# A four-layer macaron block on one core: tiles without loops, one wait per step operation, the transposed state in the down bank, moved VectorE slots

## The diff under test

The loop over iterations 4 to 29 is gone on all engines, and all 32 tiles are written out. Of the step operations, h_lo on VectorE waits for HF alone and the early matmul on TensorE for h_near alone; each waited for guess as well before. The state of a tile is transposed into the down bank DN instead of T. On VectorE the operations of several slots are later or earlier by one slot, and with them one root on GpSimd, one tanh on ScalarE and the window product on TensorE. The functions called `turn` put the fill of a slot ahead of the step of the next one in the text; the order of instructions on an engine is the same.

```diff
 TAIL_DELAY = 6
...
-            with sp.Fori(FIRST_LOOP, END_LOOP, 2) as r:
-                iteration(r, 0)
-                iteration(r + 1, 1)
-            for r in range(END_LOOP, TILES):
+            for r in range(2, TILES):
                 iteration(r, r % 2)
             for r, stage, k in after_recurrence():
                 moves(r, r % 2, k, stage)
...
-                if k == 21 and pre:
+                if k == 22 and pre:
                     root(ln_r[:], ln_mv[:, 2:3], p_mhalf[:], "lnve", "lnr", n_pre)
                 if k == 22 and isinstance(r, int) and r == 0:
                     bias_parts()
...
-                if k == 20 and traj:
+                if k == 21 and traj:
                     after(act, "dots", n_b)
                     nc.scalar.activation(th[:], A[0:GUIDES, 0:P], ACT.Tanh).then_inc(S["th"], 1)
                 if k == 25 and pre:
...
-            def iteration(r, par, rnn=True):
-                for k in range(STEPS):
-                    if rnn:
-                        step(r, par, k)
-                    fill(r, par, k)
-                    if rnn and k + 1 < STEPS:
-                        foresee(r, par, k + 1)
-                    elif not (isinstance(r, int) and r + 1 == TILES) and k + 1 == STEPS:
-                        foresee(r + 1, 1 - par, 0)
+            def turn(r, par, k):
+                fill(r, par, k)
+                n, side = (r, par) if k + 1 < STEPS else (r + 1, 1 - par)
+                if not isinstance(n, int) or 0 <= n < TILES:
+                    foresee(n, side, (k + 1) % STEPS)
+                    step(n, side, (k + 1) % STEPS)
 
             act.wait_ge(S["ones"], 1)
...
             for r, stage, k in after_recurrence():
                 fill(r, r % 2, k, stage)
 
...
-                dve.wait_ge(guess_ready, r * STEPS + (k + 1))
                 dve.wait_ge(h_ready, r * STEPS + (k + 1))
                 nc.vector.tensor_tensor(h_lo[par][:, cols], HF[:, cols], guess[par][:, cols],
                                         ALU.subtract).then_inc(hlo_ready, 1)
...
-                        nc.vector.tensor_tensor(x2[pa][:], T, x1[pa][:], ALU.add).then_inc(S["x2"], 1)
+                        nc.vector.tensor_tensor(x2[pa][:], DN[:, 0:P], x1[pa][:], ALU.add).then_inc(S["x2"], 1)
                     if pre:
                         add_eps(fp["mv"], "premv", "preve", n_pre)
                 if k == 2:
...
-                if k == 3:
                     if last:
                         after(dve, "win", n_c)
                         e_col = 1 if isinstance(r, int) and r == 3 else 0
                         nc.vector.tensor_tensor(wden[:], A[:, D:D + 1], weps[:, e_col:e_col + 1],
                                                 ALU.max).then_inc(S["wden"], 1)
-                    if first:
-                        add_eps(fa["mv"], "postmv", "postve", n_a)
+                if k == 3:
                     if pre:
                         ffn_den("pre", n_pre)
+                    if first:
+                        add_eps(fa["mv"], "postmv", "postve", n_a)
                     if last:
                         after(dve, "wden", n_c)
                         nc.vector.reciprocal(wrec[:], wden[:]).then_inc(S["wrec"], 1)
...
-                if k == 18:
-                    if traj:
-                        low(u_lo[:], T, u_hi[:], "uhi", "ulo", n_b)
-                    if pre:
-                        out_den("pre", n_pre)
+                if k == 18 and traj:
+                    low(u_lo[:], T, u_hi[:], "uhi", "ulo", n_b)
                 if k == 19 and pre:
+                    out_den("pre", n_pre)
                     out_scale("pre", n_pre)
+                if k == 20 and pre:
                     ffn_out("pre", n_pre, x1[1 - par][:], tile_of(r + 1))
-                if k == 20 and pre:
-                    after(dve, "prey", n_pre)
-                    stats(ln_bn[:], x1[1 - par][:], "lnbn")
-                    aggr(ln_mv[:, 0:2], ln_bn[:], "lnbn", "lnmv", n_pre)
                 if k == 21:
                     if pre:
-                        add_eps(ln_mv, "lnmv", "lnve", n_pre)
+                        after(dve, "prey", n_pre)
+                        stats(ln_bn[:], x1[1 - par][:], "lnbn")
                     if traj:
                         after(dve, "th", n_b)
                         nc.vector.tensor_scalar(omt[:], th[:], -1.0, 1.0, ALU.mult, ALU.add).then_inc(S["omt"], 1)
+                    if pre:
+                        aggr(ln_mv[:, 0:2], ln_bn[:], "lnbn", "lnmv", n_pre)
+                if k == 22 and pre:
+                    add_eps(ln_mv, "lnmv", "lnve", n_pre)
                 if k in (22, 24) and traj:
                     half = (k - 22) // 2
                     c = slice(half * P // 2, (half + 1) * P // 2)
...
-            def iteration(r, par, rnn=True):
-                for k in range(STEPS):
-                    if rnn:
-                        step(r, par, k)
-                    if isinstance(r, int) and r == -1:
-                        first_tile(k)
-                    if isinstance(r, int) and r == 0:
-                        prepare_guides(k)
-                    fill(r, par, k)
+            def turn(r, par, k):
+                if isinstance(r, int) and r == -1:
+                    first_tile(k)
+                if isinstance(r, int) and r == 0:
+                    prepare_guides(k)
+                fill(r, par, k)
+                n, side = (r, par) if k + 1 < STEPS else (r + 1, 1 - par)
+                if not isinstance(n, int) or 0 <= n < TILES:
+                    step(n, side, (k + 1) % STEPS)
 
             def sum_weights(loaded, i):
 
...
-                pe.wait_ge(guess_ready, r * STEPS + k)
                 pe.wait_ge(near_ready, r * STEPS + k)
                 mm(ZP[:, cols], wh_low[:], h_near[side][:, last], False, True).then_inc(zp_ready, 1)
                 for part in (2, 1, 0):
...
-                    if isinstance(r, int) and r == 1:
-                        pe.wait_ge(S["gprep"], 17)
-                    free([("v", r - 2), ("xnlo", r + 1), ("ulo", r - 2), ("posta_lo", r - 1)])
+                    free([("posty", r - 1), ("prey", r + 1)])
                     if isinstance(r, int):
                         after(pe, "hlo", r * STEPS)
-                    mm(T, guess[pa][:], id16[:], True, False)
-                    mm(T, h_lo[pa][:], id16[:], False, True).then_inc(S["hT"], 1)
-                if k == 2 and last:
+                    mm(DN[:, 0:P], guess[pa][:], id16[:], True, False)
+                    mm(DN[:, 0:P], h_lo[pa][:], id16[:], False, True).then_inc(S["hT"], 1)
+                if k == 1 and last:
                     after(pe, "vlo", r - 2)
-                    free([("x2", r)])
                     whole = isinstance(r, int) and r == 3
                     mm(A, wmats[:, 4 if whole else 0, :], v_hi[pc][:], True, False)
                     done = mm(A, wmats[:, 5 if whole else 1, :], v_lo[pc][:], False, whole)
...
+                    if isinstance(r, int) and r == 1:
+                        pe.wait_ge(S["gprep"], 17)
                     transpose(F["pre"]["xs"][:], "prexs", "prexsT", r + 2,
-                              [("x5", r - 2), ("x2", r), ("xnlo", r + 1), ("ulo", r - 2)])
+                              [("x5", r - 2), ("v", r - 2), ("xnlo", r + 1), ("ulo", r - 2)])
                 if k == 7 and first:
                     transpose(F["post"]["xs"][:], "postxs", "postxsT", r,
-                              [("prea_lo", r + 2), ("x5", r - 2), ("x2", r), ("ulo", r - 2)])
+                              [("prea_lo", r + 2), ("x5", r - 2), ("ulo", r - 2)])
...
                 if k == 7 and pre:
                     for i in (0, 1):
                         up("pre", r + 2, i, [("postg", r - 1)])
@@ -1019,7 +992,7 @@
                         up("post", r, i, [("preg", r + 2)])
                 if k == 12 and pre:
                     for i in range(4):
-                        down("pre", r + 2, i, [("posty", r - 1)])
+                        down("pre", r + 2, i, [("x2", r), ("posty", r - 1)])
                 if k == 13 and first:
                     for i in range(4, 8):
                         up("post", r, i, [("preg", r + 2)])
@@ -1031,7 +1004,7 @@
                     gram("pre", 2 * k - 29)
                 if k == 17 and traj:
                     transpose(unit[:], "unit", "unitT", r - 1,
-                              [("posta_lo", r), ("prea_lo", r + 2), ("x5", r - 2), ("x2", r)])
+                              [("posta_lo", r), ("prea_lo", r + 2), ("x5", r - 2)])
                 if k == 19 and traj:
                     free([("x5", r - 2)])
                     after(pe, "ulo", r - 1)
```

More of the change, by code:

```diff
@@ L41 @@
 TAIL_DELAY = 6
-FIRST_LOOP, END_LOOP = 4, 30
 def build(nc, x, wup_t, wdown_t, wi_t, wh_t, b_i, b_h, guides, ln_g, ln_b, ident32, ident16, diag_mask,
@@ L262, in iteration @@
                     moves(r, par, k)
-            for r in range(2, FIRST_LOOP):
```

(46 more changed lines are left out.)

## The computation

```python
x = L0_attn_x                                   # (4, 1024, 128) float32
x = x + 0.5 * _L0_ffn_ref(_layernorm(x), w_up, w_down)      # "pre": ternary FFN, 128 -> 512 -> 128
x = x + _L0_attn_ref(_layernorm(x), Wi, bi, Wh, bh)         # recurrence
x = x + 0.5 * _L0_ffn_ref(_layernorm(x), w_up, w_down)      # "post": ternary FFN
x = x + 0.5 * _L1_ffn_ref(_layernorm(x), ...)   # see below
x = x + _L1_attn_ref(_layernorm(x), guidance)   # windows of 8 differences, softmax over 64 guides
x = x + 0.5 * _L1_ffn_ref(_layernorm(x), ...)

def _L0_attn_ref(x, Wi, bi, Wh, bh):            # 4 sequences, 1024 steps
    xi = jnp.einsum('btd,hd->bth', x, Wi) + bi
    def step(h, xt):
        h_new = jnp.tanh(xt + h @ Wh.T + bh)
        return (h_new, h_new)
    _, hs = jax.lax.scan(step, h0, jnp.swapaxes(xi, 0, 1))
    return jnp.swapaxes(hs, 0, 1)

def _L0_ffn_ref(x, w_up, w_down):
    h = jax.nn.gelu(_ternary_linear(x, w_up), approximate=False)
    return _ternary_linear(h, w_down)
```

## Where the time went without the edit

| what | value |
|---|---|
| time, median of 3 runs | 831.22 us (829.32 to 832.07) |
| the profiled execution | 829.44 us |
| its span | 827.1 us |
| instructions in it | 27910 |
| TensorE matmuls busy | 586.6 us, 71% |
| TensorE weight loads busy | 384.9 us, 47% |
| VectorE busy | 557.8 us, 67% |
| ScalarE busy | 502.6 us, 61% |
| GpSimd busy | 326.3 us, 39% |
| DMA packets of instructions | 79 on one queue, 15 on another |

### Its profile

How to read it: one execution, slowest core, us unless ns; L and a number is a source line. 1 busy time by engine, 2 the same in 40 slices (tenths; PEclk the granted TensorE clock), 3 DMA queues, 4 the chain that set the end, 5 groups by cost and what they waited for, 6 DMA issues and landing times. The chain is left out here.

```text
span 827.1 us, 27910 instructions
## 1 busy us (share of the span) xinstructions
PE 586.6 (71%) x7139; PEld 384.9 (47%) x7139; DVE 557.8 (67%) x3208; ACT 502.6 (61%) x3650; POOL 326.3 (39%) x595
## 2 busy tenths in 40 slices
PE   3677777677776768867677886767777676888631
PEld 2445455455454445544454554545455454555420
DVE  5446777667676767767676776777677676677664
ACT  1566666566665656666566676656666565676621
POOL 1324434344443334444333444434344343444342
DMA  6000000000000000000000000000000000000000
GB/s 168 2 2 6 9 8 6 6 7 7 8 7 5 6 5 7 7 8 7 5 4 8 7 7 8 7 2 7 7 7 7 8 4 4 7 7 9 9 6 10
DMA packets 15570, 8.57 MB, mean 10 GB/s; under 512 B 1330, under 2 KB 15348, under 8 KB 15476
## 3 DMA queue, kind: packets, MB, share of 16 engines
q1 hardware_dynamic: 15476, 7.67, 3.3%
HBM read 3.48 MB, written 2.10 MB: 7 GB/s over the span
## 5 line engine op out<-in xcount | busy, mean ns | idle before, releaser
L402 ACT ACTIVATE guess<-ZP 128x4 f16<-128x4 f32 x1024 | 176.4, 172 | 206.4 <-PE ZP L882 189.3
L495 DVE TENSOR_TENSOR h_lo<-HF,guess 128x4 f16<-128x4 f32 x1024 | 164.7, 161 | 195.0 <-ACT HF L395 130.3
L882 PE MATMUL ZP<-h_near,wh_low 128*128 128x4 f16 x1023 | 168.2, 164 | 155.5 <-ACT h_near L396 148.5
L882 PEld LDWEIGHTS ZP<-h_near,wh_low 128*128 128x128 f16 x1023 | 106.1, 104 | 341.1 <-ACT guess L402 264.4
L882 PE MATMUL Z<-guess,wh_parts 128*128 128x4 f16 x3069 | 226.5, 167 | 0.0
L882 PE MATMUL Z<-h_lo,wh_low 128*128 128x4 f16 x1023 | 179.1, 175 | 33.8 <-DVE h_lo L495 32.5
L395 ACT ACTIVATE HF<-Z 128x4 f32<-128x4 f32 x1024 | 162.0, 158 | 41.7 <-PE Z L882 37.6
L396 ACT ACTIVATE h_near<-Z 128x4 f16<-128x4 f32 x1024 | 173.5, 169 | 0.0
L882 PEld LDWEIGHTS Z<-guess,wh_parts 128*128 128x128 bf16 x3069 | 161.5, 105 | 0.0
L882 PEld LDWEIGHTS Z<-h_lo,wh_low 128*128 128x128 f16 x1023 | 105.5, 103 | 38.1 <-DVE h_lo L495 37.1
L316 POOL TENSOR_TENSOR n_r<-n_mv,p_mhalf 128x1 f32<-128x1 f32 x64 | 34.8, 544 | 149.2 <-DVE n_mv L515 149.2
(11 more groups left out here) (194 smaller groups left out, 1382.5 us busy)
## 6 DMA issues: line engine op xcount, KB each, us to landing
result<-X SPq DMA_DIRECT2D x32, 64.0 KB, 1.6
emb_before<-emb SPq DMA_DIRECT2D x32, 62.0 KB
X<-x SPq DMA_DIRECT2D x3, 512.0 KB, 6.7
emb_before<-emb SPq DMA_DIRECT2D x32, 2.0 KB
X<-x SPq DMA_DIRECT2D x1, 448.0 KB, 3.6
w<-w_up_t SPq DMA_DIRECT2D x1, 256.0 KB, 2.9
w<-w_down_t SPq DMA_DIRECT2D x1, 256.0 KB, 3.3
wmats<-window_mats SPq DMA_DIRECT2D x1, 192.0 KB, 4.4
```

The source lines that it names most:

```text
L402: nc.scalar.activation(guess[par][:, cols], ZP[:, cols], ACT.Tanh).then_inc(guess_ready, 1)
L495: nc.vector.tensor_tensor(h_lo[par][:, cols], HF[:, cols], guess[par][:, cols], ALU.subtract).then_inc(hlo_ready, 1)
L882: return nc.tensor.matmul(dst, stationary, moving, start=start, stop=stop, skip_group_check=True)
```

## On the chip

Change in run time: -10.9%.

| | before | after |
|---|---|---|
| time, median | 831.43 us (829.32 to 832.07) | 740.28 us (739.27 to 741.09) |
| span of the profiled execution | 827.1 us | 737.5 us |
| instructions in it | 27910 | 23013 |
| TensorE matmuls busy | 586.6 us | 565.2 us |
| VectorE busy | 557.8 us | 546.4 us |

The ratio after to before is 0.8907, with a 95% interval of 0.8887 to 0.8926: 91 us less, where 41 were forecast.

The account below looks back on a forecast made before the run. The prediction took the recurrence, 1,024 successive steps of 0.70 us (717 us), to set the end. From 831.2 us it took 36 for the loop's back edge and 5 for moved slots and down bank: 790 us, range 783 to 799.

Parts of the forecast that it names:

- The dropped waits had been met already, so they give little: In each step's operations: guess ends before HF and h_near, so dropping the waits for guess gives little; no size given.
- The ring HF, h_lo, Z, HF turns in 0.70 us: In the recurrence: this chain sets each step's pace at 0.70 us, 717 us over 1,024 steps.
- The loop's turns cost 36 us: At the loop's back edge: 2.4 to 2.75 us lost at each of 13 turns, taken as 36 us.
- Straight code costs nothing in itself: In the written-out tiles: no wait of a back edge's size is expected there, so writing out adds no time.
- the other outcome that the prediction named: In the 26 newly straight tiles: instruction stalls of 2.75 us each, 72 us, giving about 867 us; chance of slower 0.04.
- The moved slots and the state in the down bank give 5 us: In the steps: these moves work on the other 15 us of lost time and win 5 us.
- The late wait that was expected for the new place of the norm's root: At the moved root of the norm: one late wait was expected, with no size given.

## Looking back

### Why the prediction was wrong

The prediction was 790 us, with 799 and 783 as bounds, and the kernel took 740.28 us. The direction was right. The main cause of the gain is one that it had put at next to nothing: the two waits for guess that each step lost. With both put back in the changed kernel it took 800.9 us, so they are worth 60.6 of the 91 us; with these two lines dropped from the kernel before and nothing else changed, it took 737.24 us, 95 us less. (In a step ScalarE makes guess, a first guess of the new state, and then the state itself, HF in fp32 and h_near in fp16; VectorE forms h_lo from HF and guess; TensorE multiplies h_near into ZP, from which the next guess comes, and h_lo into Z, from which the next HF comes.)

**"The dropped waits had been met already, so they give little."** This is the step that failed. They had indeed been met: guess ends before HF and h_near. But an operation with two waits is two instructions, and in the old order the late wait, for HF or for h_near, was the instruction of its own, while the early one rode on the operation. The operation then starts later after the release: h_lo 0.26 us behind HF instead of 0.19, ZP 0.31 us behind h_near instead of 0.22. The trace of the kernel before shows the way on VectorE: the separate wait is recorded 37 ns after HF has ended, lasts 21 ns, and h_lo starts 45 ns behind it (medians), 103 ns in all; in the changed kernel h_lo starts 32 ns after the end of HF. With both waits kept in the changed kernel and only their order turned, the step was 0.63 to 0.64 us instead of 0.70 and the kernel took 746.25 us. So 54.7 us hang on the order and 6.0 on there being a second instruction. The Trainium skill, in the page "Perfetto Trace Analysis", section "Per-instruction lifecycle: what the profiler-reported window actually captures", lets the wait of a VectorE or ScalarE operation pass in a queue beside the sequencer, after decoding, while a sequencer-only instruction keeps the sequencer until it has waited, and only then is the next one decoded; the 0.07 us of VectorE in these traces agree with that. That it is the decoding that takes the time was not measured by itself.

**"The ring HF, h_lo, Z, HF turns in 0.70 us."** The reading was right, but the ring was taken as made of fixed hand-overs, and it was not the only one. A second ring runs from h_near over ZP and, in TensorE's order, the matmul on h_lo to the next tanh. Each has a late wait of its own. With VectorE's wait alone in the changed kernel the step was 0.70 us (795.21 us in all); with TensorE's wait alone in the kernel with the loop it was 0.69 us. Dropping one wait alone shortens the step by 0.01 us at most, so a look at the step with one wait gone would have missed the effect.

**"The loop's turns cost 36 us."** With the waits as they were, writing the loop out alone won 36.4 us (832.33 to 795.97). The size was met partly by luck. The prediction counted 13 stalls; the 13 turns have 12 returns, and their stalls were 31 us over the median step. The rest came from other slow steps, less a median step that grew from 0.700 to 0.706 us. And it was no property of loops: it went with a VectorE body of 353 instructions, whose kernel loaded 79 packets on one instruction queue over the run, against 17 with a body of 289. The kernel that only lost the two waits keeps its loop, has no stall at the turns and took 737.24 us. With VectorE's wait alone dropped from the kernel before, the stalls and the packets went as well, and the kernel took 776.11 us though TensorE kept both its waits. Turning the order of the waits left the body at 353 and the stalls at 2.75 us, with 780.95 us. That VectorE waits for instructions there is a reading of the packets, which come and go with the stalls. So the two parts of the change overlap: the dropped waits would have freed the loop too. Where between 289 and 353 instructions the stall sets in, and whether the place of the body in the program counts, was not tried; nor was a body with 64 instructions more of another kind, so that it is their number and not that they are waits is not shown.

The Trainium skill, in the page "Advanced Engine Details and Errata", section "ISA Cache", gives an engine other than TensorE 32 KB for instructions. The fetching at every turn looks like a limit of that kind, but that size doesn't explain it here: putting back VectorE's 1,024 waits in the written-out kernel raised that queue's packets from 64 to 72, of 8.2 KB each, which makes about 64 bytes an instruction, so by this estimate the body of 353 is 22.6 KB and the one of 289 is 18.5 KB, both under 32 KB. The runs don't show what decides between them.

**"Straight code costs nothing in itself."** Nearly. No tile that was written out has a stall like that of a turn, so the other outcome that the prediction named, 867 us with such a stall in every newly straight tile, did not come. Written out with two waits per step operation, the kernel had in most tiles one step of 0.9 to 1.1 us, three to four steps earlier in each tile, and a median step of 0.706 us where the loop had 0.700, 6 us over all the steps. The whole change with one wait per operation has only 9 steps over 0.8 us.

**"The moved slots and the state in the down bank give 5 us."** The sign was wrong: with the old waits and no loop, the kernel took 795.97 us with the slots and the bank as before and 800.9 us with them changed, 4.9 us more. The late wait that was expected for the new place of the norm's root did not come: VectorE waited for that root 0.8 us in all, where it had waited 0.7. At the shorter step the slots and the bank were not measured apart from the loop: the whole change took 740.28 us (ratio 0.8907, 0.8887 to 0.8926), the dropped waits alone 737.24 us (0.8858, 0.8843 to 0.8873), so writing the loop out and moving slots and bank together bring nothing then, and cost about 3 us, with intervals that don't meet. Which of the moves costs was not tried.

The sum, with the waits of the changed kernel taken last: 36.4 us from the loop, minus 4.9 for slots and bank, plus 60.6 for the waits, 92 us beside the 91 measured. These are differences of neighbouring kernels, so they have to add up; the split holds for this order alone. Taken first, the waits bring all of it, 95 us.

### What to carry to other kernels

Where a short step is repeated a thousand times, look at which wait rides on each operation: let it be the one that is met last (here the one written first), and drop the ones that another wait implies, as HF's implies guess's, since ScalarE makes guess before HF. A sign of a wrong order is an operation that the list of waits says was released by something long done, or by issue, though it needs something later; here TensorE's weight load showed it (268.4 us put down to guess) and VectorE's h_lo did not. Before a loop is written out, count the instructions of its body on each engine and the packets on the instruction queues: the body that went with more packets at every turn stalled its engine for 2.5 to 2.8 us here, and 64 fewer instructions cured it as well as unrolling did.

### What the runs showed of the hardware that was not expected

- The place of a late wait is worth 0.07 us on VectorE (0.26 against 0.19 us from the start of HF to that of h_lo) and 0.09 us on TensorE (0.31 against 0.22 us from the start of h_near to that of ZP).
- A loop whose VectorE body is 289 instructions and TensorE's 983 (a matmul counted as two) turned with no stall, 0.64 us from step to step. With 353 on VectorE each of the 12 returns took 2.5 to 2.8 us more, and 62 more packets of 8.2 KB (0.65 MB in 79) were loaded, about five a turn. ScalarE's body, 311 instructions in the trace, is the same in both kernels, so it brought none of the 62.
- Two late waits in two rings of nearly equal length: taking away VectorE's left the step at 0.69 us, taking away TensorE's left it at 0.70 us, taking away both made it 0.63 to 0.64 us.
- An instruction takes about 64 bytes by the packets (an estimate from the written-out kernels): 1,024 more on VectorE brought 8 more packets of 8.2 KB on one instruction queue (64 to 72), and 1,022 more on TensorE brought 4 more on the other (57 to 61, 0.93 to 1.00 MB).
